# First-batch softmax sums inverted by Ln, Exp and a Newton step, sums and route steps reordered, and the last down products split

## What was changed

- The first batch's sums of exponentials (`head_totals`) are made for all 512 tokens before the products with the values. ACT takes their Ln, and Exp of its negative in two halves, as a first value r of the inverse; DVE makes miss = sum * r and scaled = -value * r, and (miss - 2) * scaled is the attended value after one Newton step. Two reciprocals and two products of DVE go. The table set that ACT loads ahead of this holds both functions, and the small activation that had triggered the load is gone.
- The second batch's sums and values (`later_values`, `later_totals`) stand between the turns of the first batch's normalised rows; before, they stood behind the first gate and the first up product. The second batch's shifted scores go ahead of the first batch's projection, and its exponentials ahead of the high part of the sixth weight pair.
- `turn_rows(0)`, `spread(1)` and `project(1)` each stand behind more units' work on PE.
- The down products of the last two units were plain float32 products of unsplit operands; now they are split into high parts (ACT) and low parts (DVE) as the others are, the very last in halves.

```diff
 RING = NEAR[0] + 1
 H_BUFS = 3
-RAW_DOWN = (UNITS - B, UNITS - 1)
+ENDING = (UNITS - B, UNITS - 1)
 ROWS = P // HG
...
         act_g = [sb(f"act_g{j}", [P, SEQ]) for j in range(2)]
         h = [sb(f"h{j}", [P, SEQ]) for j in range(H_BUFS)]
+        end_hi = [pick_r[:, 0:SEQ], yn_hi[:, 0:SEQ]]
+        end_lo = [pick_r[:, SEQ:2 * SEQ], yn_lo[:, 0:SEQ]]
         h_hi = [q_hi[:, j * SEQ:(j + 1) * SEQ] for j in range(2)]
         h_lo = [q_lo[:, j * SEQ:(j + 1) * SEQ] for j in range(2)]
...
         smax_bank = [bank[1], bank[1]]
         shift_bank = [[bank[4], bank[5], bank[2], bank[3]], [bank[5], bank[2], bank[3], bank[7]]]
-        sum_bank = [[bank[0], bank[4]], [bank[1], bank[5]]]
+        total_bank, value_bank = bank[0], bank[4]
+        sum_bank = [bank[1], bank[5]]
         proj_bank = [[bank[0], bank[4]], [bank[1], bank[1]]]
-        yn_bank = [[bank[6], bank[1]], [bank[1], bank[1]]]
+        yn_bank = [[bank[6], bank[3]], [bank[1], bank[1]]]
         router_bank = [bank[7], bank[7]]
         acc = [bank[0], bank[1]]
...
             low_part(2)
             deviation(1, 0, 4, 1)
             for n in range(3, UNITS):
-                if n not in RAW_DOWN:
+                if n not in ENDING:
                     low_part(n)
                 if n in (6, 8, 9):
...
@@ -584,6 +592,15 @@
                 act.wait_ge(score_t_done[b], g + 1)
                 nc.scalar.activation(probs[:, b, g], shift_bank[b][g][:], ACT.Exp,
                                      scale=HD ** -0.5).then_inc(probs_ready[b], 1)
+
+            def seeds():
+
+                act.wait_ge(totals_done, 1)
+                nc.scalar.activation(row(inverse, 0), total_bank[:], ACT.Ln).then_inc(logs_ready, 1)
+                act.wait_ge(logs_ready, 1)
+                for half in range(2):
+                    cols = stretch(inverse, 0, 2 * half, 2 * half + 2)
+                    nc.scalar.activation(cols, cols, ACT.Exp, scale=-1.0).then_inc(seeds_ready, 1)
             def sigmoid(b):
...
@@ -644,18 +661,19 @@
             deviation(1)
             normalise(1, range(TPB))
             evacuate(row(xn_hi, 1), xn_bank[1][:], xn_t_done[1], 1, xn_hi_ready[1])
-            load_table(ACT.Exp)
+            act.wait_ge(table, tables[0])
+            nc.scalar.preload_act_table_set("natural_log_exp_and_others")
             query(1)
             for g in range(HG):
                 exps(0, g)
-            high_weights(0)
-            high_weights(1, 2, 3, 4, 5)
+            high_weights(0, 1, 2)
+            seeds()
             evacuate(row(smax_t, 1), smax_bank[1][:], smax_t_done[1], 1, smax_t_ready[1])
-            exps(1, 0)
-            exps(1, 1)
-            exps(1, 2)
+            high_weights(3, 4)
+            for g in range(HG):
+                exps(1, g)
+            high_weights(5)
             evacuate(stretch(yn_hi, 0, 0, 2), yn_bank[0][0][:, 0:2 * P], yn_t_done[0], 1, yn_hi_ready[0])
-            exps(1, 3)
             evacuate(stretch(yn_hi, 0, 2, 4), yn_bank[0][1][:, 2 * P:4 * P], yn_t_done[0], 2, yn_hi_ready[0])
             load_table(ACT.Sigmoid)
...
@@ -705,13 +723,20 @@
                     route_high(1)
                 silu(n)
                 for m in weighted_at(n - 1):
-                    if m not in RAW_DOWN:
+                    if m not in ENDING:
                         high_part(m)
                 if n == PAIRS + 1:
                     rows(1)
                 if n == PAIRS + LAG + 1:
                     act.wait_ge(down_done, PAIRS + 1)
                     nc.scalar.activation(row(result, 0), acc[0][:], ACT.Copy).then_inc(result_ready[0], 1)
+            act.wait_ge(h_ready, UNITS - B)
+            nc.scalar.activation(end_hi[0], h[(UNITS - B) % H_BUFS][:], ACT.Copy).then_inc(h_hi_ready, 1)
+            for half in range(2):
+                cols = slice(2 * half * P, 2 * (half + 1) * P)
+                act.wait_ge(last_gu_ready, half + 1)
+                nc.scalar.activation(end_hi[1][:, cols], h[(UNITS - 1) % H_BUFS][:, cols],
+                                     ACT.Copy).then_inc(h_hi_ready, 1)
             act.wait_ge(down_done, UNITS + 1)
             for half in range(2):
...
@@ -779,14 +804,42 @@
                                         in_=score_bank(b, t)[:].rearrange("p (g h k) -> p g h k", g=HG, k=KEYS),
                                         op=ALU.max, axis=AXIS_X).then_inc(smax_ready[b], 1)
-            def attended(b, half):
-
-                where = sum_bank[b][half]
-                cols = slice(b * SEQ + 2 * half * P, b * SEQ + 2 * (half + 1) * P)
-                dve.wait_ge(av_done[b][half], 1)
+            def attended_first():
+
+                def ends(half):
+                    return slice(2 * half * P, 2 * (half + 1) * P)
+
+                def miss(half):
+                    dve.wait_ge(seeds_ready, half + 1)
+                    mark(nc.vector.tensor_tensor(row(inverse, 1)[:, ends(half)], total_bank[:, ends(half)],
+                                                 row(inverse, 0)[:, ends(half)], ALU.mult))
+
+                def scaled(half):
+                    dve.wait_ge(values_done, 1)
+                    mark(nc.vector.scalar_tensor_tensor(row(att_t, 0)[:, ends(half)], value_bank[:, ends(half)], -1.0,
+                                                        row(inverse, 0)[:, ends(half)], ALU.mult, ALU.mult))
+
+                def corrected(half, behind):
+                    dve.wait_ge(vec_step, steps[0] - behind)
+                    nc.vector.scalar_tensor_tensor(row(att_t, 0)[:, ends(half)], row(inverse, 1)[:, ends(half)], 2.0,
+                                                   row(att_t, 0)[:, ends(half)], ALU.subtract,
+                                                   ALU.mult).then_inc(att_ready[0], 1)
+
+                miss(0)
+                scaled(0)
+                miss(1)
+                corrected(0, 1)
+                scaled(1)
+                corrected(1, 0)
+
+            def attended(half):
+
+                where = sum_bank[half]
+                cols = slice(SEQ + 2 * half * P, SEQ + 2 * (half + 1) * P)
+                dve.wait_ge(av_done[half], 1)
                 step(nc.vector.reciprocal(inverse[:, cols], where[:, 2 * P:4 * P]))
                 nc.vector.tensor_tensor(att_t[:, cols], where[:, 0:2 * P], inverse[:, cols],
-                                        ALU.mult).then_inc(att_ready[b], 1)
+                                        ALU.mult).then_inc(att_ready[1], 1)
             def residual(b, lo, hi, count):
...
@@ -991,6 +1043,14 @@
                 cols = slice(half * 2 * P, (half + 1) * 2 * P)
                 nc.vector.tensor_tensor(h[n % H_BUFS][:, cols], up_bank[n % 2][:, cols], act_g[n % 2][:, cols],
                                         ALU.mult).then_inc(last_gu_ready, 1)
+            dve.wait_ge(h_hi_ready, UNITS - 1)
+            nc.vector.tensor_tensor(end_lo[0], h[(UNITS - B) % H_BUFS][:], end_hi[0].bitcast(F32),
+                                    ALU.subtract).then_inc(last_lo_ready, 1)
+            for half in range(2):
+                cols = slice(half * 2 * P, (half + 1) * 2 * P)
+                dve.wait_ge(h_hi_ready, UNITS + half)
+                nc.vector.tensor_tensor(end_lo[1][:, cols], h[n % H_BUFS][:, cols], end_hi[1][:, cols].bitcast(F32),
+                                        ALU.subtract).then_inc(last_lo_ready, 1)
         @block.tensor
...
@@ -1083,23 +1143,42 @@
                     nc.tensor.matmul(shift_bank[b][g][:], neg_pick_r[rows_of(g), g], query_for(smax_t, b, g),
                                      start=False, stop=True).then_inc(score_t_done[b], 1)
-            def head_sums(b, half):
-
-                pe.wait_ge(v_own_ready[b], 1)
-                pe.wait_ge(probs_ready[b], HG)
-                if half == 0:
-                    pe.wait_ge(*((xn_lo_ready[1], 1) if b == 0 else (smax_t_ready[b], 1)))
-                tokens = slice(2 * half * P, 2 * (half + 1) * P)
+            def head_totals():
+
+                pe.wait_ge(probs_ready[0], HG)
+                pe.wait_ge(xn_lo_ready[1], 1)
+                for tokens in (slice(0, 2 * P), slice(2 * P, 4 * P)):
+                    for g in range(HG):
+                        last = nc.tensor.matmul(total_bank[g * ROWS:(g + 1) * ROWS, tokens],
+                                                local_head[:].rearrange("p h d -> p (h d)"), probs[:, 0, g, tokens],
+                                                start=True, stop=True)
+                last.then_inc(totals_done, 1)
+
+            def head_values():
+
+                pe.wait_ge(v_own_ready[0], 1)
+                for tokens in (slice(0, 2 * P), slice(2 * P, 4 * P)):
+                    for g in range(HG):
+                        last = nc.tensor.matmul(value_bank[g * ROWS:(g + 1) * ROWS, tokens], v_own[:, 0, g],
+                                                probs[:, 0, g, tokens], start=True, stop=True)
+                last.then_inc(values_done, 1)
+
```

(84 more changed lines are left out.)

## The program it belongs to

```python
s = einsum('bhqd,bhkd->bhqk', q, k) / sqrt(8)
x = x + einsum('bhqk,bhkd->bhqd', softmax(s), v) @ Wo + bo        # q from layernorm(x); k, v from ctx
f = layernorm(x)
scores = sigmoid(f @ gate_weight.T)
combine = weights of the 6 best experts within the 4 best groups, normalised, * 2.5
out = x + sum_e combine[:, e] * ((silu(f @ Wg[e].T) * (f @ Wu[e].T)) @ Wd[e].T) + shared(f)
```

## Where the time went without the edit

| | |
|---|---|
| profiled execution's own time / its span | 118.78 / 117.0 us |
| granted TensorE clock, mean | 0.997 |
| PE / weight loads / DVE / ACT / POOL busy | 105.7 / 75.1 / 81.3 / 73.0 / 79.5 us |
| PE busy within 17 to 33 us | 12.35 of 16 us |
| PE busy within 33 to 50 us; POOL | 16.18 of 17 us; 15.96 us |
| PE busy within 50 to 64 us | 13.55 of 14 us |
| PE busy within 64 to 108 us | 43.98 of 44 us |
| start to start of fp32r matmuls of 512 columns in that stretch | 0.23 us |
| last matmul ends / last copy of the result begins | 113.9 / 113.94 us |

### One profiled run, no edit

How to read it: one execution, slowest core, us unless ns; L and a number is a source line. 1 busy time by engine, 2 the same in 40 slices (tenths; PEclk the granted TensorE clock), 3 DMA queues, 4 the chain that set the end, 5 groups by cost and what they waited for, 6 DMA issues and landing times.

```text
span 117.0 us, 1798 instructions
## 1 busy us (share of the span) xinstructions
PE 105.7 (90%) x547; PEld 75.1 (64%) x547; DVE 81.3 (69%) x211; ACT 73.0 (62%) x138; POOL 79.5 (68%) x87
## 2 busy tenths in 40 slices
PE   5989779792999999799989999999999999999990
PEld 1444334461467877488857786778888888888850
DVE  0489878987399987885842999976582687577510
ACT  5154799309998958559789555473744665647501
POOL 6869987827139999995895964572644795664710
PEclk9999999999999999999999999999999999999998
DMA  2999800000000014664000000002666572000002
GB/s 97 263 372 425 353 3 0 8 0 0 0 0 0 3 39 178 212 203 116 0 0 6 0 3 0 0 11 79 201 196 214 176 221 95 0 3 0 0 0 90
DMA packets 4889, 10.43 MB, mean 89 GB/s; under 512 B 848, under 2 KB 1104, under 8 KB 4752
## 3 DMA queue, kind: packets, MB, share of 16 engines
q1 hardware_dynamic: 4736, 10.20, 25.9%
q10 hardware_dynamic: 144, 0.13, 0.3%
HBM read 9.67 MB, written 0.66 MB: 88 GB/s over the span
## 4 chain that ended last, share of the span: by engine, by line
PE 55%; POOL 14%; ACT 12%; DVE 8%; DMA 5%; issue 3%; SPq 1%; ACTq 0%
PE bank L1003 16%; PE bank L999 15%; PE bank L1000 15%; POOL w_lo L472 8%; DMA small<-small_dram 5%; POOL q_lo L492 3%; ACT L549 3%; DVE routes L787 3%; POOL raw_w L487 2%; ACT routes L562 1%; PE bank L1211 1%; ACT yn L570 1%; DVE q_lo L771 1%; ACT q_hi L580 1%; DVE smax L778 1%
## 5 line engine op out<-in xcount | busy, mean ns | idle before, releaser
L492 POOL TENSOR_TENSOR q_lo<-h,q_hi 128x512 fp32r<-128x512 f32 x31 | 40.0, 1295 | 20.9 <-ACT q_hi L623 20.9
L623 ACT ACTIVATE q_hi<-h 128x512 fp32r<-128x512 f32 x31 | 19.5, 629 | 17.7 <-PE bank L1003 13.6
L999 PE MATMUL bank<-yn_hi,w_hi 128*128 128x512 f32 x68 | 27.8, 409 | 0.0
L1000 PE MATMUL bank<-yn_hi,w_lo 128*128 128x512 f32 x68 | 26.9, 396 | 0.0
L1003 PE MATMUL bank<-yn_lo,w_hi 128*128 128x512 f32 x68 | 26.8, 395 | 0.0
L607 ACT ACTIVATE act_g<-bank 128x512 f32<-128x512 f32 x34 | 20.2, 593 | 6.8 <-PE bank L1003 4.4
L888 DVE TENSOR_TENSOR bank<-bank,act_g 128x512 f32<-128x512 f32 x20 | 13.9, 698 | 11.9 <-ACT act_g L607 6.4
L472 POOL TENSOR_TENSOR w_lo<-raw_w,w_hi 128x384 fp32r<-128x384 f32 x17 | 16.9, 1013 | 5.3 <-ACT w_hi L600 5.3
L999 PEld LDWEIGHTS bank<-yn_hi,w_hi 128*128 128x128 f32 x68 | 12.8, 188 | 3.9 <-DVE h L904 0.7
L1003 PEld LDWEIGHTS bank<-yn_lo,w_hi 128*128 128x128 f32 x68 | 12.8, 188 | 3.1
L1000 PEld LDWEIGHTS bank<-yn_hi,w_lo 128*128 128x128 f32 x68 | 12.8, 188 | 2.6
(11 more groups left out here) (145 smaller groups left out, 152.2 us busy)
## 6 DMA issues: line engine op xcount, KB each, us to landing
routes<-route_rows_dram SPq DMA_DIRECT2D x40, 128.0 KB, 3.0
raw_w<-weights_dram SPq DMA_DIRECT2D x2, 576.0 KB, 7.0
raw_w<-weights_dram SPq DMA_DIRECT2D x1, 1152.0 KB, 11.6
raw_w<-weights_dram SPq DMA_DIRECT2D x1, 960.0 KB, 9.3
routes<-x_tok_dram SPq DMA_DIRECT2D x2, 256.0 KB, 3.6
small<-small_dram SPq DMA_DIRECT2D x1, 288.0 KB, 5.6
small<-small_dram SPq DMA_DIRECT2D x1, 257.0 KB, 3.4
out_t_dram<-att_t SPq DMA_DIRECT2D x1, 256.0 KB, 2.9
```

What stands on the lines that cost most here:

```text
L492: nc.gpsimd.tensor_tensor(h_lo[n % 2], product_of(n), h_hi[n % 2].bitcast(F32), ALU.subtract).then_inc(h_lo_ready, 1)
L623: nc.scalar.activation(h_hi[n % 2], product_of(n), ACT.Copy).then_inc(h_hi_ready, 1)
L999: nc.tensor.matmul(out, lhs_t[0], rhs[0], start=start, stop=False)
L1000: nc.tensor.matmul(out, lhs_t[1], rhs[0], start=False, stop=False)
```

## On the chip

The changed kernel takes 117.77 us (median of 20 runs, 117.47 to 119.26), the kernel before, run beside it, 120.78 us (20 runs, 118.61 to 122.41). The medians stand 3.01 us, or 2.5%, apart. The times of one kernel fall into steps by the granted TensorE clock of the execution (its mean, 1.000 at full speed), so this document compares executions of equal clock with each other, and counts separately how many keep the full clock.

| kernel | executions | at clock 0.995 or above | their median, us | median of all, us |
|---|---|---|---|---|
| before (beside the experiments) | 46 | 9 | 118.73 | 120.0 |
| changed | 20 | 14 | 117.67 | 117.77 |

A forecast was written before the change was run, and what follows sets the result against it. The first batch's chain was taken to bound the kernel to about 33 us, GpSimd from 34 until TensorE's wait at 48.17, full TensorE from about 60. 118.78 - 0.9 (first batch) - 0.45 (end) = 117.4 us, range 116.4 to 118.7.

The forecast's parts named there:

- TensorE then only waits longer: 0.9 is kept, not 2.9: Moving the second batch's sums frees 2 us of TensorE at 31 to 34 us, but GpSimd's unchanged order allows no gain.
- The base: Time of the kernel before from which the prediction subtracted its gains: 118.78 us.
- the later routes stay about even: The routes and spreads after the first batch's start were to stay about even, with no term in the sum.
- The first batch's chain: Replacing two reciprocals of 1.76 us moves normalisation, table loads, first silu and GpSimd's start up by about 0.9 us.
- the second attended half: First batch, after six vector passes of 0.42 us: ready at about 23.95 us instead of 24.6.
- The second half's statistics: In the first batch, ahead of normalisation: they start at about 25.05 us instead of 25.88.
- the slower case that I named: Ln and Exp force two 1.28 us table loads in the first batch, late route rows delay the second: about 120.3 us.
- The end: Last down products: two float32 products (0.86, 0.88 us) become six of 0.23, with copy and subtraction before them; gains 0.45 us.

## Review

### Why the prediction was right in direction and too small

The prediction was 117.4 us, 1.4 less than the 118.78 us of the three runs it started from; measured were 117.77 against 120.78 us side by side, 3.01 us less. That 117.77 lies so near 117.4 is in part luck: the prediction started from an execution at full clock, and most executions of the changed kernel keep it. The main cause of the outcome is that two effects add up: a path that is shorter by 1.06 us (117.67 against 118.73 us, executions at full clock alone), and a TensorE clock that is kept in 14 of 20 executions instead of 9 of 46. The second makes up the rest, 1.95 us of the 3.01 (1.17 us when the 46 executions, median 120.0, are the base), and it was not in the sum.

- **The step that failed** was "TensorE then only waits longer: 0.9 is kept, not 2.9", which gave the moved sums of the second batch no worth. They stand where TensorE had been 0.88 of 2 us busy (27 to 29 us), and an execution of the kernel before that was profiled at a lower clock ran at half clock from 29 to 36 us, right behind that gap (0.67 of 2 us busy there). Products of zeros in the gaps of the kernel before won 1.15 us of the median and nothing at full clock (118.71 against 118.73), and 7 of 12 executions kept the clock. With the sums put back alone, the changed kernel took 120.60 us and no execution of 12 kept it; with products of zeros in the places they had left, it took 118.92 and half of them did. With the reciprocals put back alone 8 of 12 kept it, with the plain products at the end 6 of 6, so neither of these parts is the reason. Together this shows that open time ahead of 29 us costs the clock in many executions. It does not in all: the execution of the kernel before profiled first had the same gap and kept 1.00. Nor is all of the lost clock explained: with the sums put back, one of two stretches at half clock began at 18 us, ahead of anything that run moved.
- **The base**, too, was a rare execution: the page before showed clock 0.997 and 118.78 us, but only 9 of 46 executions of that kernel reach 0.995. The three times, 118.61, 118.78 and 120.97, held the sign of it: they lie on two different steps.
- **The sums also have a worth at full clock, and I had said none.** Put back with their places filled, the kernel takes 118.30 us at full clock, 0.63 more than changed. GpSimd starts equally early there (33.23 and 33.33 us), but the turn of the routing weights, which the change puts behind more units, comes later, so ACT waits 1.29 us for it (0.85 in the changed kernel) and GpSimd 0.29. So "the later routes stay about even" held at best because the sums had left TensorE's way. The parts don't add: seeds 0.54, end 0.39 and sums 0.63 us make 1.56, and the whole change wins 1.06 at full clock. That the later routes and spreads cost some of the difference is likely, but they were not put back by themselves.
- **The first batch's chain: right mechanism, 0.9 predicted, 0.71 measured.** The prediction let Ln and Exp give the first values of the inverses (the seeds), six vector passes finish them, and all up to GpSimd's start (34.04 before, 33.33 after) move along. With the reciprocals put back alone, the kernel is slower by 0.54 us at full clock, and its GpSimd starts 0.51 us later: that is what the seeds are worth. That the second attended half, predicted for 23.95, is there at 23.90 is luck, because two errors cancel: the first five passes start about 0.33 us apart, not 0.42, so the first half is there at 22.61 instead of 23.05, but the last pass takes 0.92 us where its twin took 0.42. (The stated parts, six passes of 0.42 from 21.3, give 23.82.) The second half's statistics moved up by 0.73 us, as far as this half did (24.63 to 23.90). The prediction put 0.83 there, rounded to 0.9, although its own halves (24.6 to 23.95) move by 0.65. Some 0.2 of the 0.71 are not the seeds': with the reciprocals put back alone, they start at 20.06 instead of 20.29 us. The likely source, not tried by itself, is that the second batch's query starts at 15.73 instead of 15.91 us, where the small activation that had triggered the table load (0.20 us) is gone.
- **No further table load**: one load of 1.28 us as before, and Ln and the two Exps run back to back from 20.11 and 20.74 us. So the slower case that I named did not come up. The Trainium skill, "ScalarE: Activation LUTs", section "Table sets: the hidden batching unit", says that one set holds both functions; the trace agrees: six loads in all, as before, and none at the seeds.
- **The end: 0.45 predicted, 0.31 to 0.39 measured.** With the plain products put back alone the last copy begins 0.34 us later against the same start of GpSimd, and the kernel takes 118.05 us.

The clock itself: in the rows it has two levels, 1.00 (2.4 GHz) and 0.50 (1.2 GHz); other figures are stretches that hold both. The kernel before takes 118.73, 119.94, 121.02 or 122.01 us by how much of the time it is at the lower one, about 1.1 us from step to step; the profiled execution of 121.94 us was at it from 19 to about 23 and from 29 to about 36 us. The Trainium skill, "TensorE: Matmul & The Clock Gate", section "What's actually happening", says that a gate sets the clock by how busy TensorE has been lately. The trace of that execution agrees: 0.50 from 30 to 36 us, behind 0.67 us of work in the 2 us from 27 to 29. The one profiled first kept 1.00 behind 0.88 us of work in the same stretch.

Open: why an execution of the kernel before fell to half clock from 19 to 23 us as well, where the sums add nothing; why with the sums put back all 12 executions lost two steps of the clock or more (0.971 and 0.957), while no execution of the changed kernel lost more than one (0.985); where those six of the changed kernel lost it, since none of them was profiled; and why the same kernel loses clock in some executions and not in others.

### What to carry to other kernels

Work moved into TensorE's idle time can pay more than the chain of waits shows: 2 us of sums that, by the chain, only made TensorE wait later also kept the clock up more often for what came next. A single profile may be of an execution that kept the clock, so look at the spread of the times first, list the granted clock of each execution, and compare at equal clock before a gain is put down to the path. A cheap test is to put products of zeros into the gaps: if the median falls while the best times stay, it is the clock.

### What was not expected of the hardware

- Short gaps can cost clock. In the kernel before, the longest single wait of TensorE between 18 and 34 us was 1.3 us, and in one of two profiled executions it ran at half clock from 29 to 36 us behind such waits.
- The loss comes late: with the sums put back, the granted clock was still 1.00 while TensorE was idle (0.44 of 2 us busy from 27 to 29 us) and 0.53 from 31 to 33 us, when it was full.
- 512 columns of Ln took 0.60 us and 256 columns of Exp about 0.36 us on ACT, against 1.75 us for 256 columns of reciprocal on DVE.
- The last of the six vector passes took 0.92 us where an equal pass took 0.42. It ran beside GpSimd's subtraction of weight parts (22.61 to 23.61) and ended 0.29 us behind it; in the three other traces with the seeds it took 0.92 or 0.93 and ended 0.28 us behind the same subtraction. Two earlier passes beside such a subtraction (20.87 to 21.89) took 0.42 and 0.41, but read one operand from a bank of PSUM. Whether GpSimd held the pass up was not tried; at 0.42 the second half would have been ready half a microsecond sooner.
